# Four layers of graph network, mixer and experts on one core: how often TensorE signals while GpSimd gathers rows

**Trace summary.** One profiled execution on the slowest core, in us unless ns is written; L12 is line 12 of the kernel. 1 busy time (PEld: TensorE's weight loads), 2 busy tenths in 40 slices (PEclk: granted clock), 3 DMA queues, 4 the chain that ended last, 5 costly groups with the idle time before them and its releaser, 6 DMA issues. The chain is left out here.

```text
span 10744.2 us, 96914 instructions
## 1 busy us (share of the span) xinstructions
PE 6468.3 (60%) x28182; PEld 4885.1 (45%) x28182; DVE 4868.8 (45%) x13417; ACT 2050.8 (19%) x5036; POOL 4486.4 (42%) x4412
## 2 busy tenths in 40 slices
PE   0001126999986855555755555444945788785499
PEld 0000005888864533334533333334833666664366
DVE  7561126888863522223332222353132666665433
ACT  0000003444432300000120000012211222222222
POOL 0546754666630066665016666202021666662000
PEclk9997558999997977777867777666976788887699
DMA  0001002333320233332013333103931222231000
GB/s 12 6 1 30 4 6 87 83 83 83 83 54 13 78 97 92 93 93 72 13 37 93 93 92 93 44 0 127 310 118 32 74 81 80 80 81 37 9 12 19
DMA packets 404417, 697.24 MB, mean 65 GB/s; under 512 B 154143, under 2 KB 267784, under 8 KB 403421
## 3 DMA queue, kind: packets, MB, share of 16 engines
q0 software_dynamic: 206848, 480.68, 16.5%
q1 hardware_dynamic: 197076, 210.68, 6.2%
HBM read 631.46 MB, written 59.47 MB: 64 GB/s over the span
## 5 line engine op out<-in xcount | busy, mean ns | idle before, releaser
L631 PE MATMUL sum_sum<-sum_rows,sum_hot 128*125 128x256 f32 x3520 | 1320.9, 540 | 1196.2 <-issue 468.9
L647 POOL DMA_INDIRECT att_rows<-el_table,dst_order_row x1520 | 1592.9, 1048 | 1070.0 <-issue 352.7
L631 PEld LDWEIGHTS sum_sum<-sum_rows,sum_hot 128*125 128x125 f32 x3520 | 898.4, 268 | 1618.9 <-issue 518.3
L595 POOL DMA_INDIRECT sum_rows<-rel_table,src_order_row x880 | 843.1, 958 | 1080.2 <-ACTq L586 673.6
L595 POOL DMA_INDIRECT sum_rows<-el_table,dst_order_row x880 | 843.6, 959 | 942.4 <-ACTq L586 536.5
L550 POOL DMA_INDIRECT dst_order_record<-records,dst_order_row x784 | 812.9, 1037 | 588.2 <-PEq L454 297.2
L608 DVE TENSOR_TENSOR gnn_acc<-gnn_acc,sum_sum 125x256 f32 x440 | 184.7, 420 | 1868.4 <-DMA ffn0e_w<-in_L_ffn_eW_dram 649.5
L1120 PE MATMUL att_sum<-att_rows,att_hot 128*125 128x265 f32 x1280 | 500.2, 557 | 222.3 <-ACT att_part L1187 213.8
L1120 PEld LDWEIGHTS att_sum<-att_rows,att_hot 128*125 128x125 f32 x1280 | 348.6, 286 | 333.5 <-issue 240.6
L647 POOL DMA_INDIRECT dst_order_record<-el_table,dst_order_row x240 | 270.5, 1127 | 462.3 <-SPq L947 301.4
L789 PE MATMUL att_found<-gnn_to_dst,att_hot_t 125*128 x1760 | 437.8, 392 | 3.9 <-ACT att_hot_t L838 3.9
(11 more groups left out here) (774 smaller groups left out, 12775.6 us busy)
## 6 DMA issues: line engine op xcount, KB each, us to landing
block_w<-in_L_ffn_W_dram SPq DMA_DIRECT2D x112, 512.0 KB, 6.3
block_w<-in_L_ffn_W_dram SPq DMA_DIRECT2D x56, 1024.0 KB
att_rows<-el_table,dst_order_row POOLq DMA_INDIRECT x1520
rel_table<-open_st SPq DMA_DIRECT2D x25, 784.0 KB
sum_rows<-rel_table,src_order_row POOLq DMA_INDIRECT x880
sum_rows<-el_table,dst_order_row POOLq DMA_INDIRECT x880
dst_order_record<-records,dst_order_row POOLq DMA_INDIRECT x784
pairs<-zeros SPq DMA_DIRECT2D x1, 7168.0 KB
```

The lines of the kernel that those rows point to most:

```text
L595: nc.gpsimd.indirect_dma_start(rows[l][:, g, :], None, table, bass.IndirectOffsetOnAxis(ap=o["row"][:, k:k + 1], axis=0)).then_inc(s[f"row ...
L631: last = nc.tensor.matmul(sums[u % SUMS][:, 0:D], hot[u % HOTS][:, g, :], rows[l][:, g, :], start=(g == 0), stop=(g == G - 1))
L647: nc.gpsimd.indirect_dma_start(rows[l][:, g, 0:width], None, table, bass.IndirectOffsetOnAxis(ap=o["row"][:, k:k + 1], axis=0)).then_inc(s ...
```

**Old kernel.**

| what | us |
|---|---|
| median of 3 runs | 10741.05 |
| profiled execution, its own time | 10745.99 |
| its span | 10744.2 |
| TensorE matmul busy | 6468.3 (60%) |
| VectorE busy | 4868.8 (45%) |
| GpSimd busy | 4486.4 (42%) |
| ScalarE busy | 2050.8 (19%) |

**Reference program.**

```python
# layer 1: relation weights, summed at the source node
# layer 2: sum of the neighbours' rows times edge_weight
# layer 3: attention over incoming edges
logits = a_s[src] + a_d[dst] + a_e
logits = jax.nn.leaky_relu(logits, NEG_SLOPE)
m = jax.ops.segment_max(logits, dst, num_segments=N)
p = jnp.exp(logits - m[dst])
z = jax.ops.segment_sum(p, dst, num_segments=N)
alpha = p / (z[dst] + EPS)
msg = xp[src] * alpha[:, :, None]
out = jax.ops.segment_sum(msg, dst, num_segments=N)
...
# around every layer i
xn = _layernorm(x, axis=-1)
x = x + graph_part(xn, ...) + mixer_part(xn, ...)
x = x + experts_part(_layernorm(x, axis=-1), ...)
```

**Change tried.** In the plain sums TensorE signals once in four units, the row lanes grow from 4 to 10, the one-hot buffers from 4 to 14, two sums share a PSUM bank (16 slots), and VectorE adds a sum ten units behind. In the sort with gathers beside it TensorE signals once a turn (8 transposes) and no longer after each half. In the opening of layer 0 the two units of a tile share a signal and one ScalarE copy. The attention of layer 3 gets a third sum buffer; for its bank the nodes' and the returned weights' PSUM tiles are put into one.

```diff
-LANES_S = 4
+LANES_S = 10
+BATCH = 4
+HOTS_S = 14
+SLOTS_S = 16
+BEHIND = 10
...
 def build_sort(nc, c, tag, T, turned, pool_work=None):
+    per_signal = blocks if pool_work else blocks // 2
+    signals = blocks // per_signal
...
-                    if b % 4 == 3:
+                    if b % per_signal == per_signal - 1:
                         last.then_inc(s["turned"], 1)
...
-                act.wait_ge(s["turned"], 2 * n + 1)
+                act.wait_ge(s["turned"], signals * n + 1)
...
-                dve.wait_ge(s["turned"], 2 * n + 2)
+                dve.wait_ge(s["turned"], signals * (n + 1))
...
+def batches_of(u):
+
+    return u // BATCH + 1
...
 def build_sums(nc, c, tag, table, o, w, acc):
...
+        banks = [ctx.enter_context(nc.psum_tensor(f"{tag}_sum{l}", [R, 2, D], F32)) for l in range(SLOTS_S // 2)]
+        slot = lambda u: banks[u % SLOTS_S // 2][:, u % 2, :]
...
                     if u >= LANES_S:
-                        pool.wait_ge(s["summed"], u - LANES_S + 1)
+                        pool.wait_ge(s["batch_summed"], batches_of(u - LANES_S))
...
+                def make_hot(u):
+                    if u >= HOTS_S:
+                        dve.wait_ge(s["batch_summed"], batches_of(u - HOTS_S))
...
+                    if u % BATCH == 0:
+                        dve.wait_ge(s["batch_summed"], batches_of(u))
+                    dve.wait_ge(s["step"], steps)
+                    return v.tensor_tensor(to, to, slot(u), ALU.add)
+
+                dve.wait_ge(s["cleared"], 1)
+                for n in range(UNITS_S + BEHIND):
+                    if n < UNITS_S:
+                        last = make_hot(n)
+                    if n >= BEHIND:
+                        last = add(n - BEHIND, n)
+                    last.then_inc(s["step"], 1)
...
             def _(pe):
                 for u in range(UNITS_S):
                     l = u % LANES_S
+                    pe.wait_ge(s["step"], u + 1)
                     pe.wait_ge(s[f"rows_in{l}"], 16 * G * (u // LANES_S + 1))
-                    pe.wait_ge(s["hot_ready"], u + 1)
-                    if u >= SUMS:
-                        pe.wait_ge(s["added"], u - SUMS + 2)
                     for g in range(G):
-                        last = nc.tensor.matmul(sums[u % SUMS][:, 0:D], hot[u % HOTS][:, g, :], rows[l][:, g, :], start=(g == 0), stop=(g == G - 1))
-                    last.then_inc(s["summed"], 1)
+                        last = nc.tensor.matmul(slot(u), hot[u % HOTS_S][:, g, :], rows[l][:, g, :], start=(g == 0), stop=(g == G - 1))
+                    if u % BATCH == BATCH - 1:
+                        last.then_inc(s["batch_summed"], 1)
...
 def build_attend3(nc, c, o, table, to_dst, attr, slope, top, acc, last):
-        score_p, node_p, back_p = ps("score_p", [M, K]), ps("node_p", [M, K]), ps("back_p", [P, G, 128])
-        sums = [ps(f"sum{l}", [R, 512]) for l in range(2)]
+        score_p, back_p = ps("score_p", [M, K]), ps("way_p", [P, G, 128])
+        node_p = back_p[0:M].rearrange("m g x -> m (g x)")
+        sums = [ps(f"sum{l}", [R, 512]) for l in range(SUMS_B)]   # SUMS_B = 3
...
                 def flip(b):
                     if b:
                         pe.wait_ge(s["bounded"], b)
+                        pe.wait_ge(s["back_ready"], b)
...
                 def give_back(b):
                     pe.wait_ge(s["exped"], b + 1)
+                    pe.wait_ge(s["nodes_ready"], b + 1)
...
                     pe.wait_ge(s["scaled"], u + 1)
-                    if u >= 2:
-                        pe.wait_ge(s["parted"], u - 1)
+                    if u >= SUMS_B:
+                        pe.wait_ge(s["parted"], u - SUMS_B + 1)
...
 def build_open(...):          # pair=True for the opening of layer 0 alone
+        per = 2 if pair else 1
+        parts = [unit_p[n // per][:, n % per * 512:n % per * 512 + 512] for n in range(4)]
...
-                        act.wait_ge(s["unit"], i * NUG + u + 1)
+                        act.wait_ge(s["unit"], (i * NUG + u) // per + 1)
...
-                        if n_u >= 4:
-                            pe.wait_ge(s["unit_out"], n_u - 3)
+                        if n_u >= 4 and n_u % per == 0:
+                            pe.wait_ge(s["unit_out"], (n_u - 4) // per + 1)
...
-                        last.then_inc(s["unit"], 1)
+                        if n_u % per == per - 1:
+                            last.then_inc(s["unit"], 1)
```

More of the change, by code:

```diff
@@ L32 @@
 BIG = 200000.0
-LANES_S = 4
+LANES_S = 10
[3 more added lines that the diff above has]
+BEHIND = 10
 HOTS = 4
-SUMS = 4
-LAG = 2
 REC = 4
@@ L573, in _ @@
             own(v.tensor_copy(o["row"][:], o["record"][:, :, 0]))
+def batches_of(u):
+    return u // BATCH + 1
 def build_sums(nc, c, tag, table, o, w, acc):
+    assert UNITS_S % BATCH == 0 and HOTS_S >= BEHIND + BATCH and SLOTS_S >= BEHIND + BATCH and BATCH % 2 == 0
     with ExitStack() as ctx:
         rows = [ctx.enter_context(nc.sbuf_tensor(f"{tag}_rows{l}", [P, G, D], F32)) for l in range(LANES_S)]
-        hot = [ctx.enter_context(nc.sbuf_tensor(f"{tag}_hot{l}", [P, G, R], F32)) for l in range(HOTS)]
-        sums = [ctx.enter_context(nc.psum_tensor(f"{tag}_sum{l}", [R, 512], F32)) for l in range(SUMS)]
-        with phase(nc, tag, "hot_ready", "summed", "added", *[f"rows_in{l}" for l in range(LANES_S)]) as s, nc.Block() as block:
+        hot = [ctx.enter_context(nc.sbuf_tensor(f"{tag}_hot{l}", [P, G, R], F32)) for l in range(HOTS_S)]
+        banks = [ctx.enter_context(nc.psum_tensor(f"{tag}_sum{l}", [R, 2, D], F32)) for l in range(SLOTS_S // 2)]
+        slot = lambda u: banks[u % SLOTS_S // 2][:, u % 2, :]
+        with phase(nc, tag, "cleared", "batch_summed", "step", *[f"rows_in{l}" for l in range(LANES_S)]) as s, nc.Block() as block:
             @block.gpsimd
@@ L600, in _, with add @@
                 v = nc.vector
-                v.memset(acc[:], 0.0).then_inc(s["added"], 1)
-                def add(u):
+                v.memset(acc[:], 0.0).then_inc(s["cleared"], 1)
+                def make_hot(u):
+                    if u >= HOTS_S:
+                        dve.wait_ge(s["batch_summed"], batches_of(u - HOTS_S))
+                    for g in range(G):
+                        k = u * G + g
+                        last = v.tensor_scalar(hot[u % HOTS_S][:, g, :], c["iota"][:, 0:R], o["node"][:, k:k + 1], w[:, k:k + 1], ALU.is_equal, ALU.mult)
+                    return last
+                def add(u, steps):
                     at = dve.value_load(o["tile"][0:1, u:u + 1], min_val=0, max_val=TILES - 1)
                     to = acc[:, bass.ds(at, 1), :].rearrange("p t d -> p (t d)")
[L606 to L620, removed]
+                    if u % BATCH == 0:
[9 more added lines that the diff above has]
+                    last.then_inc(s["step"], 1)
             @block.tensor
@@ L866 @@
 HOTS_B = SUMS_WAIT + 3
+SUMS_B = 3
 def mark_lasts(nc, c, tag, o, last):
@@ L1020, in raise_top @@
                     k = u % 2
-                    small = sums[k][:, E:W]
+                    of_unit = sums[u % SUMS_B]
+                    small = of_unit[:, E:W]
                     tile[u] = load_tile(dve, o, u)
@@ L1028, in raise_top @@
                         dve.wait_ge(s["corr_ready"], u - 1)
-                    own(v.tensor_scalar(absent[k][:], sums[k][:, W:W + 1], 1.0, FAR, ALU.subtract, ALU.mult))
+                    own(v.tensor_scalar(absent[k][:], of_unit[:, W:W + 1], 1.0, FAR, ALU.subtract, ALU.mult))
                     v.scalar_tensor_tensor(new[k][:], small, absent[k][:], old, ALU.add, ALU.max).then_inc(s["raised"], 1)
@@ L1116, in add_up @@
                     pe.wait_ge(s["scaled"], u + 1)
-                    if u >= 2:
-                        pe.wait_ge(s["parted"], u - 1)
+                    if u >= SUMS_B:
+                        pe.wait_ge(s["parted"], u - SUMS_B + 1)
                     for g in range(G):
-                        done = t.matmul(sums[u % 2][:, 0:W + 1], hot[u % HOTS_B][:, g, :], rows[u % LANES_B][:, g, :], start=(g == 0), stop=(g == G - 1))
+                        done = t.matmul(sums[u % SUMS_B][:, 0:W + 1], hot[u % HOTS_B][:, g, :], rows[u % LANES_B][:, g, :], start=(g == 0), stop=(g == G - 1))
                     done.then_inc(s["summed"], 1)
@@ L1186, in share @@
                     for h in range(H):
-                        done = a.activation(part[k][:, h, :], sums[k][:, h * (C + 1):(h + 1) * (C + 1)], ACT.Copy, scale=corr[k][:, H + h:H + h + 1])
+                        done = a.activation(part[k][:, h, :], sums[u % SUMS_B][:, h * (C + 1):(h + 1) * (C + 1)], ACT.Copy, scale=corr[k][:, H + h:H + h + 1])
                     done.then_inc(s["parted"], 1)
@@ L1303, in store_rows, with build_open @@
     eng.dma_start(to[EVEN:R], frm[EVEN:R]).then_inc(sem, 16)
```

(30 more changed lines are left out.)

**Estimate beforehand.** The prediction took the interplay of GpSimd's gathers and TensorE's signals as the bound. Its terms, 65 + 110 + 285 + 80 = 540 us, took 10,741 to 10,201; it said 10,210 us, range 10,110 to 10,390.

**After the run.** The kernel needs nearly the same time, 0.49% less.

The changed kernel takes 10691.78 us (median of 9 runs), the kernel before 10743.61 us beside it: a ratio of 0.9951, 95% interval 0.9941 to 0.9962, or 52 us less where 531 were forecast. One run of each kernel, 14,198 us after and 11,445 us before, was far slower than the rest; the ratio is that of the other runs.

The account below looks back on a forecast made before the run.

Parts of the forecast that it names:

- signals of TensorE that pass one per about 11 us beside a stream of gathers: Sort, first opening and sums: beside gathers TensorE's signals pass one per about 11 us, so fewer signals save time.
- 65 us in the sort: Sort: seven late signals cost 79.8 us; one signal per turn should meet none, ScalarE starting later; net -65 us.
- 110 us in the opening: First opening: five fewer signals per ten units save 56 us; its part after the last gather mostly goes, -110 us.
- The sums: forecast 285 us: Relation and neighbour sums: one signal in four units and ten lanes remove nearly all GpSimd stops and TensorE waits, -285 us.
- its strongest rival: Delay lasts until GpSimd stops; deeper lanes make stops rarer and longer, VectorE and bank add waits: about 10,780 us; slower 0.03.
- The attention: forecast 80 us: Last attention: a third buffer removes TensorE's 242.5 us wait for the copied share; matmuls, VectorE and gathers come next, -80 us.
- The two added waits for the shared bank: Last attention: the two waits added for the shared bank are met an iteration earlier.
- Signals of VectorE and ScalarE are not held up: Beside a stream of gathers only TensorE's signals are delayed; those of VectorE and ScalarE pass without delay.
- The sign: Whole kernel: faster, chance 0.95; within 0.2% 0.02, slower 0.03.
- the three terms that rested on the signals: Sort 65 us, first opening 110 us, and relation and neighbour sums 285 us, all from giving TensorE's signals more rarely.

**Why the prediction was wrong.**

**The main cause of the 52 us is the third sum buffer in layer 3's attention.** With that part alone on the old kernel it took 10,692.55 us, a ratio of 0.9948 (0.9931 to 0.9964), and the whole change has 0.9951 (0.9941 to 0.9962). Signals given more rarely, in the sort, in the first opening and in the sums, are worth nothing measurable beside it: two intervals that overlap leave room for a few microseconds, and the trace shows about 5 in the two layers of sums.

**The step that failed: "signals of TensorE that pass one per about 11 us beside a stream of gathers".** From copies 11.20 us apart in the first opening the prediction took a price per signal, which fewer signals would save. In these two stages, the sort and the opening, the time follows the number of TensorE's instructions instead. A unit of the opening has 4 recorded matmuls with 4 weight loads, 8 instructions, 11.20 / 8 = 1.40 us each; a turn of the sort has 8 transposes with 8 weight loads, 16 x 1.40 = 22.4 us, and late turns were indeed 22.4 us apart in the old kernel. With half the signals the copies came 22.40 us apart, for twice the work, and the late turns of the sort stayed 22.4 us apart. The rows of these two stages could not tell the readings apart before: in both a signal stood for 8 instructions. A stage with 16 a signal could: in the old sums of layer 1 the signals near 4200 us came 6.3, 9.8 and 14.7 us after one another (VectorE's adds at 4185.04, 4191.30, 4201.10 and 4215.81 us), which is no constant price, neither per signal nor per instruction. The forecast of 65 us in the sort and 110 us in the opening both hang on this, and both measured nothing (the next stage begins at 1690.9 us for 1690.0).

**The sums: forecast 285 us, measured 16 us in the gathers and about 5 with their tails.** This is the largest term, and it failed by a step of its own. The prediction took GpSimd's own pace, 0.95 + 0.30 us a gather, as the floor, and its stops (148 and 143 us a layer) as waste that deeper buffers remove. They are not waste. Behind GpSimd something needs 1.400 us for each gather. With TensorE's work moved behind all 880 gathers of a layer, GpSimd started some 190 gathers 1.25 us apart and from there on one per 1.40 us, though it waited for no engine; and the first TensorE signal came 1231.8 and 1231.9 us after the first gather, though GpSimd and the DMA engines had been idle for over 25 us. In no run here did VectorE get the last signal of 880 such gathers sooner than 1232 us after the first of them; in the old kernel the gathers alone took 1249 us. Deeper lanes made the stops rarer and longer, 40 of 3.7 us to 26 of 5.7 us: 28 gathers from one stop to the next took 39.65 us before (4215.93 to 4255.58 us) and 32 took 45.31 us after (4229.25 to 4274.56 us), 1.416 us a gather both times. The prediction had named this as its strongest rival, a delay that lasts until GpSimd stops, so that deeper lanes only make stops rarer and longer, and gave a slower kernel 0.03; the stops came as that rival said, the extra time it feared did not.

That the floor is neither TensorE's nor VectorE's was shown from both sides. Half of TensorE's matmuls gave gathers over 1227 and 1230 us, with VectorE's last add 1242 us after the first gather; half of their columns and of VectorE's adds 1241 us; a memset of GpSimd after every gather, 97 us more work in a layer, 1250 us with the stops down from 148 to 22 and 30 us. Eight more TensorE instructions a unit gave 1273 and 1280 us, about 20 ns each, while each of those left out gave back 6 to 7 ns: TensorE's instructions do cost a little beside the gathers, and why more when they are added is not shown.

The same number fits the other stages. In the sort of the changed kernel 204 record gathers begin at 334.75 us; 334.75 + 204 x 1.40 = 620.4 us (a pause of 3 us behind the 14th would make it 621.8). The last of them ends at about 604 us, VectorE's last late signal comes at 610.87 us and the first prompt one at 622.92 us. In layer 0's attention 880 x 1.40 = 1232 us stand against 1515 us of gathers that wait for TensorE's work, and ScalarE's 211 waits for TensorE's turned tiles between 1700 and 3200 us are at most 2.5 us each.

The Trainium skill (Perfetto Trace Analysis, Summary: the profiler window per engine type) says that a TensorE row ends at an estimate and hides the way of its semaphore. The traces agree and put a size on what can be hidden: at least 15 us between the matmul rows and their signal with all gathers ahead of TensorE's work.

**The attention: forecast 80 us; the stage is 62 us shorter with the whole change and 45 us with that part alone, which made the kernel 49 us faster.** The mechanism was right: TensorE's wait for the copied share, 242.5 us in 1,210, is nearly gone (14.4 us in 1,140 with the part alone). What it gave was mis-sized because other things closed in: TensorE now waits 102.8 us for VectorE's one-hot matrices ahead of its transposes (4.8 us in the whole stage before), and its mean granted clock in the stage fell from 0.79 to 0.76 with the whole change and 0.75 with the part alone, between the levels of 1.2 and 2.4 GHz, with more of the time at the lower one; the same matmuls were busy for 1215 and 1234 us where it had been 1179. The two added waits for the shared bank show up in no long wait, as forecast.

Right were the mechanism of the attention term and "Signals of VectorE and ScalarE are not held up" (in the sort of the changed kernel TensorE starts at 576.82 us on what VectorE ended at 576.77). The sign was right too, but by the attention alone: the three terms that rested on the signals, 460 of the 540 us, brought about 5.

**Open.** What takes the 1.400 us is not settled. It is not the moving of rows: record gathers of 16 bytes a row and table gathers of 1 KB a row show the same 1.40 us, and the DMA engines stand still while signals are held: with all gathers ahead of TensorE's work the last rows had landed and released TensorE at 4996.20 us, and the first signal came at 5022.94. The Trainium skill (NOTIFIC — the notification-queue block, § 7.1) says that this block's internal pipeline backpressures its producers rather than lose a record. That would be a candidate of the right kind, and no run here tests it; nor whether a launch without a profiler would show the same hold.

**What to carry to other kernels.**

Before deepening buffers against an engine's stops, divide the stage's span by the count of what it issues: here 1249 us / 880 = 1.42 us a gather before, and 1.41 after, while the visible row said 1.25. Then do the same from one stop to the next: most stretches of the old kernel were 28 gathers in 39.0 to 39.7 us, at nearly the same price as the whole. A price per gather that holds from stretch to stretch points to a backlog; if the stops' total also stays put when their count changes, it is one, and buffers only move it. For a delay that looks like one per signal, compare stages with different work between signals before pricing it, and test with one signal for two.

What is left to gain would be fewer gathers, which no run here tried, or a shorter wait in stages whose other work takes more than 1.40 us a gather, as the attention of layer 3 with 1515 us for 880. Other work put on GpSimd between gathers was nearly free here: 97 us of memsets in a layer made its gathers 10 us longer, and the kernel, at 10,683 us in one run, no slower than the changed one.

**What the runs showed of the hardware.**

- A gather by GpSimd of 128 rows costs 1.400 us of a hidden resource (1231.8 and 1231.9 us for 880), beside 1.25 us that its rows and gaps show. Where GpSimd waited for no other engine it ran ahead for some 190 gathers, and then its own rows grew from 0.946 to 1.095 us, one gather per 1.40 us with the gap.
- While this is behind, TensorE's signals come late: in the sort and the first opening at 1.40 us for each instruction ahead of them (22.4 us for 16, 11.20 us for 8). It goes on after GpSimd and the DMA engines are idle: with all 880 gathers ahead of TensorE's work the first signal came 29 us after the last gather's row had ended. Signals of VectorE and ScalarE are not held: TensorE starts 0.05 us after the VectorE row it waits for in the new sort (576.77 and 576.82 us) and 0.05 us after the ScalarE copy it waits for in the old opening (1160.25 and 1160.30 us).
- The matmul rows look normal at first: 44 matmuls in 12.18 us, and only then one per 2.80 us, all ahead of the first signal. A late signal is seen in the idle time of who waits for it, here put down to a DMA that had no part in it.
